# Doing suspect rows over in 96 columns, with more products on VectorE, and moving the flag and the last group into other places

## The chip, the core and the metric

The kernel runs on one core of one Trainium2 chip. The metric is the device time of one execution in microseconds. The engines are TensorE (PE in the profile; PEld is its loading of stationary operands), VectorE (DVE), ScalarE (ACT), GpSimd (POOL) and SyncE (SP), which here only starts DMAs. A "q" behind an engine's name (POOLq) marks its sequencer.

## The reference

`x` is 4096 x 128 in fp32, `adj` a 4096 x 4096 matrix of 0 and 1 with about 16 ones in a row, `W` 128 x 128, `a` 256 x 1. Two layers, each with a residual sum and a layer norm:

```
x = layernorm(x + max_over_neighbours(x, adj))          # 0 where a row has no neighbour
h = x @ W
e = leaky_relu((h @ a[:128])[:, None] + (h @ a[128:])[None, :], 0.2)
valid = (adj > 0) & (h.sum(axis=1) != 0)[None, :]
att = where(valid, softmax(where(valid, e, -1e9), axis=1), 0)
L = valid.sum(axis=1); top = att.max(axis=1)
w = where(att >= 1e-4, att, 0) * L[:, None]; w = where(top > 1e-4, w, 0)
x = layernorm(x + elu(h + w @ h))
```

## The kernel before

Each engine runs its own program, in the order in which it is written; engines wait for one another by semaphores only. The 4096 rows are 8 groups of 4 tiles of 128 rows, the 4096 columns 32 segments of 128.

The first stage (to about 700 us) turns `adj`, finds each row's neighbours, gathers them and takes the maximum, and makes the first layer's output. It is not touched by the change.

The attention stage goes through 48 parts of 6 or 4 segments (`ORDER`), each for one group of 512 rows, in a loop of steps that every engine's program has. In step i ScalarE makes the relu of 512 columns for each segment (L865), VectorE multiplies the part by the turned adjacency (`mask_piece`, L1694), and TensorE multiplies by `h` and sums over segments (`weigh`, L1236). After a group's last part VectorE takes the sums (`take_sums`, L1756 to L1778), then come a logarithm and an exponential on ScalarE, the residual sum, statistics, a square root on ScalarE (`deviation1`, L914), and the scaling (`finish`, L1817 and L1822), whose result SyncE stores (L574). These sums keep all weights, without the threshold of 1e-4. So each group also marks its suspects, rows in which a weight may lie below the threshold (`find_suspects`, `place_suspects`, `take_list`, L1786 to L1848). TensorE counts them (L1247 to L1252) and lists them (L1259); `base` is their number so far. Between table-based functions of different kinds (logarithm, exponential, square root) ScalarE has an ACT_TABLE_LOAD.

After the loop the suspects, up to 128, are done over exactly, as one tile:

- VectorE makes their indices and a diagonal of each row's constants (L1926 to L1941); GpSimd gathers their rows of `adj` in four quarters (L730) and their rows of the first layer's output (L735).
- TensorE spreads the constants over the partitions (L1305), ScalarE copies one half and takes the exponential of the other (L956, L957), VectorE multiplies them (L1944).
- For each of the 32 segments there are two products of 128 sources by 128 suspects, `ex_rise` and `ex_one`. VectorE makes those of the first quarter, 8 segments (L1959, L1960), ScalarE the 48 of the other three (L963, L964).
- VectorE takes the larger (L1968), zeroes what is below the threshold (L1970) and multiplies by the turned adjacency (L1976), a quarter at a time. TensorE turns the quarters (L1312) and multiplies with `h` (L1319), two instructions for each segment.
- VectorE and ScalarE make the output rows (L1995 to L2015), and GpSimd scatters them into `out` (L742), after it has waited for the stores of all groups.

Last comes the flag: VectorE reduces a number of counters to four columns (L2022 to L2046), TensorE sums them over the partitions (L1334), and VectorE makes one integer of them (L2048 to L2052). It says whether the fast way was allowed at all (not more than 128 suspects, among others). TensorE, VectorE, ScalarE and SyncE wait for the last store and for the flag, load it and branch over `dense()`, a slow program that is not run on these inputs. GpSimd waits for its store alone. Line 162, the start of the block, is the line of the closing instructions of all engines.

Of the kernel before, what the change touches and what calls it, by code (L numbers as in the profile page):

```python
# [11 lines left out]
P = 128  # L12
# [75 lines left out]
SHIFT_SLACK = 8.0  # L88
CHUNK = 32
# [56 lines left out]
class Tally:  # L146
# [10 lines left out]
    def after(self, n):  # L157
        self.eng.wait_ge(self.sem, n)


def build(nc, x, adj, W, a, out, adjT, x1_all, h_all, d_all, v_all):
    with ExitStack() as ctx:
# [134 lines left out]
        ex_one = adj_flat[:, 0:N].rearrange("p (s e) -> p s e", e=P)  # L297
        ex_rise = x_flat[:, 0:N].rearrange("p (s e) -> p s e", e=P)
        ex_rho = rho2[:, 0, 0:P]
        ex_inv = rho2[:, 0, P:2 * P]  # L300
# [208 lines left out]
        def _(sp):  # L509
# [238 lines left out]
        def _(act):  # L748
# [167 lines left out]
            for i in range(len(ORDER) + STEPS_AFTER):  # L916
# [39 lines left out]
            nc.scalar.copy(ex_inv, psS[:, 0, 0:P])  # L956
            nc.scalar.activation(ex_rho, psS[:, 0, P:2 * P], ACT.Exp, bias=cols[:, 3:4], scale=1.0 - ALPHA  # L957
# [36 lines left out]

            act.wait_ge(ex_stored, 16)
            act.wait_ge(flag_ready, 1)
            with act.If(act.value_load(flag_int[0:1, 0:1], min_val=0, max_val=1) > 0):
                dense()

        @block.tensor  # L1000
        def _(pe):
# [261 lines left out]
            for i in range(len(ORDER) + STEPS_AFTER):  # L1263
# [31 lines left out]
                for g in range(GROUPS):  # L1295
# [4 lines left out]
                    if i == ENDS[g] + 3:  # L1300
# [5 lines left out]
                             start=True, stop=True).then_inc(ex_spread, 1)  # L1306
            pe.wait_ge(u_ready, GROUPS)
# [24 lines left out]

            pe.wait_ge(flag_ready_cols, 1)
            nc.tensor.matmul(psC[:, 0:4], ones[:, :], flag_cols[:, :], start=True, stop=True).then_inc(flag_spread, 1)  # L1334
# [21 lines left out]

            pe.wait_ge(ex_stored, 16)
            pe.wait_ge(flag_ready, 1)
            with pe.If(pe.value_load(flag_int[0:1, 0:1], min_val=0, max_val=1) > 0):
                dense()  # L1360

        @block.vector
        def _(dve):
# [485 lines left out]

            for i in range(len(ORDER) + STEPS_AFTER):  # L1850
                if 0 < i < len(ORDER):
# [90 lines left out]
            finish(GROUPS - 1)  # L1942
# [6 lines left out]
            def of_sources(cols_of, c):  # L1949
                return cols_of[:, c * QUARTER:(c + 1) * QUARTER].unsqueeze(2).to_broadcast([P, QUARTER, P])  # L1950

            def of_rows(row):
                return row.unsqueeze(1).to_broadcast([P, QUARTER, P])

# [3 lines left out]
            def ex_products():  # L1958
                ex.mark(V.tensor_tensor(quarter(ex_rise, 0), of_rows(ex_rho), of_sources(rf_col[:, :], 0), ALU.mult))  # L1959
                ex.mark(V.tensor_tensor(quarter(ex_one, 0), of_rows(ex_inv), of_sources(h_f[:, :, ZCOL], 0), ALU.mult))  # L1960

            def ex_weights(c):
# [3 lines left out]
                else:  # L1966
# [6 lines left out]
            def ex_mask(c, done):  # L1973
                dve.wait_ge(ex_turned, c + 1)
                ex.after(done)
                V.tensor_tensor(quarter(ex_rise, c), quarter(ex_one, c), ex_turn_home[c], ALU.mult).then_inc(ex_w_ready, 1)  # L1976

            ex_products()
            ex_weights(0)
            done = [ex.n]  # L1980
            ex_weights(1)
# [8 lines left out]
            ex_mask(3, done[3])  # L1990
            a = ex.mark(V.tensor_tensor(exact_at[:, 3:4], ex_least[:, :], info[:, GATE_COL:GATE_COL + 1], ALU.mult))
# [25 lines left out]


            def check(i, *args, **kw):
                return mark(V.tensor_scalar(chk[:, i:i + 1], *args, **kw))  # L2020

            V.tensor_reduce(chk[:, 2:3], pick_count[:, :], AX.X, ALU.add)  # L2022
            V.tensor_reduce(chk[:, 3:4], list_sums[:, :, 0], AX.X, ALU.add)
            V.tensor_reduce(chk[:, 4:5], list_sums[:, :, 1], AX.X, ALU.add)
            V.tensor_reduce(chk[:, 10:11], rest_count[:, :], AX.X, ALU.add)
            V.tensor_reduce(chk[:, 5:6], over_sums[:, :], AX.X, ALU.add)
            V.tensor_reduce(chk[:, 7:8], deg[:, :], AX.X, ALU.min)
            V.tensor_scalar(junk[:, :, :].rearrange("p t c -> p (t c)")[:, 0:SEGS], h_seg[:, :, VCOL], 0.0, 0.0,
                            ALU.is_equal, ALU.add, accum_out=chk[:, 8:9])
            a = mark(V.tensor_scalar(chk[:, 0:1], chk[:, 0:1], D_RANGE, None, ALU.is_gt))  # L2030
            V.tensor_scalar(chk[:, 1:2], chk[:, 1:2], S_RANGE, None, ALU.is_gt)
            V.tensor_scalar(chk[:, 11:12], chk[:, 11:12], SHIFT_SLACK, None, ALU.is_gt)
            a = mark(V.tensor_scalar(chk[:, 9:10], base[:, 0:1], float(P), None, ALU.is_gt))
            after(a)
            a = mark(V.tensor_scalar(chk[:, 7:8], chk[:, 7:8], 0.5, None, ALU.is_lt))
            after(a)

            V.tensor_tensor(flag_cols[:, 0:1], chk[:, 3:4], chk[:, 10:11], ALU.subtract)
            V.tensor_scalar(flag_cols[:, 1:2], chk[:, 2:3], float(TILES * SEGS), None, ALU.add)
            V.tensor_tensor(chk[:, 4:5], chk[:, 4:5], chk[:, 5:6], ALU.add)  # L2040
            V.tensor_tensor(chk[:, 7:8], chk[:, 7:8], chk[:, 8:9], ALU.add)
            V.tensor_tensor(chk[:, 9:10], chk[:, 9:10], chk[:, 11:12], ALU.add)
            a = mark(V.tensor_tensor(chk[:, 0:1], chk[:, 0:1], chk[:, 1:2], ALU.add))
            after(a)
            V.tensor_tensor(flag_cols[:, 2:3], chk[:, 4:5], chk[:, 7:8], ALU.add)
            V.tensor_tensor(flag_cols[:, 3:4], chk[:, 0:1], chk[:, 9:10], ALU.add).then_inc(flag_ready_cols, 1)  # L2046
            dve.wait_ge(flag_spread, 1)
            V.tensor_scalar(flag[:, :], psC[:, 0:4], 0.0, None, ALU.not_equal).then_inc(flag_checked, 1)  # L2048
            dve.wait_ge(flag_checked, 1)
            V.reduce_max(flag1[:, :], flag[:, :], axis=AX.X).then_inc(flag_checked, 1)  # L2050
            dve.wait_ge(flag_checked, 2)
            V.tensor_copy(flag_int[:, :], flag1[:, :]).then_inc(flag_ready, 1)  # L2052
# [76 lines left out]

            dve.wait_ge(ex_stored, 16)  # L2130
            dve.wait_ge(flag_ready, 1)
# [26 lines left out]
```

## Time and profile before

| | |
|---|---|
| time, median of 3 runs | 944.92 us (943.18 to 947.7) |
| the profiled execution's own time | 951.18 us |
| its span, first to last instruction | 949.4 us |
| mean granted TensorE clock | 0.847 |
| TensorE busy | 725.3 us, 76% |
| VectorE busy | 586.1 us, 62% |
| ScalarE busy | 585.2 us, 62% |
| GpSimd busy | 329.9 us, 35% |

The shares of busy time are means over all stages. All of the change lies behind 820 us, and the chain of waits and the timelines of that stretch say what it touches. In a timeline's row the bracket behind an instruction is the idle time of its engine before it, and the engine and line that ended it. Start times count from the first instruction of the span.

### The profile page before, as it was taken

To read this page: it belongs to the slowest core of one execution; us is meant where nothing else is said; L and a number is where in the kernel's file an instruction comes from. 1 tells how busy PE (TensorE), PEld (TensorE's weight loads), DVE (VectorE), ACT (ScalarE), POOL (GpSimd) and SP (SyncE) were. 2 spreads that over 40 slices of the span, in tenths; PEclk is the share of its full clock that TensorE was granted. 3 is DMA by queue.
4 is the path that set the end of the run, shared out by engine and by line. 5 is a ranking of instruction groups with operands and counts; after the bars stand their busy time and mean duration, and the time that the engine had idled before them with its cause. 6 is when DMAs were issued, how large, how long until landed. Compare 5 with 4: busy or idle time off the path is not lost.

```text
span 949.4 us, 17279 instructions
## 1 busy us (share of the span) xinstructions
PE 725.3 (76%) x6605; PEld 529.3 (56%) x6675; DVE 586.1 (62%) x1319; ACT 585.2 (62%) x861; POOL 329.9 (35%) x310
## 2 busy tenths in 40 slices
PE   4999469659677946955966783688999798999843
PEld 2566236325334523632633441387999698999832
DVE  4668129337525724833752662499957699999673
ACT  5998248328425724822842653578785799999570
POOL 4101751761462374176157136406860000000020
PEclk9999669668957957976986795789999999999957
DMA  9977436444364434744536121222413123232030
GB/s 187 210 152 157 76 73 134 96 90 103 85 123 88 110 72 82 156 85 88 101 94 129 40 71 27 89 77 80 123 38 101 56 87 87 73 109 59 12 59 2
DMA packets 60512, 87.37 MB, mean 92 GB/s; under 512 B 7714, under 2 KB 33326, under 8 KB 60428
## 3 DMA queue, kind: packets, MB, share of 16 engines
q0 software_dynamic: 27328, 42.14, 26.2%
q1 hardware_dynamic: 33100, 44.10, 14.8%
q8 instruction: 55, 0.90, 0.4%
q14 instruction: 29, 0.24, 0.1%
HBM read 108.12 MB, written 21.04 MB: 136 GB/s over the span
## 4 chain that ended last, share of the span: by engine, by line
PE 35%; DVE 19%; another core or an unknown queue 19%; ACT 10%; issue 10%; POOL 5%; DMA 0%; POOLq 0%; DVEq 0%; ACTq 0%
PE psS L1046 13%; PE psA L1017 5%; PE psR L1027 5%; PE psR L1236 3%; DVE x_split L1694 3%; POOL G L699 3%; DVE acc L1447 3%; DVE adj_in L1694 3%; ACT hot L784 2%; ACT at_home L777 2%; PE psC L1061 2%; PE psC L1065 2%; ACT adj_in L865 1%; ACT x_split L865 1%
## 5 line engine op out<-in xcount | busy, mean ns | idle before, releaser
L1447 DVE TENSOR_TENSOR acc<-acc,psS 128x1024 f32<-128x1024 f32 x120 | 146.2, 1218 | 246.9 <-remote 161.2
L1046 PE MATMUL psS<-hot,x_split 128*128 128x512 bf16 x698 | 217.5, 418 | 51.3 <-issue 41.3
L784 ACT ACTIVATE hot<-psR,is_none 128x512 bf16<-128x512 f32 x256 | 168.6, 703 | 105.4 <-remote 71.9
L699 POOL DMA_INDIRECT G<-in_x_dram,idx x160 | 178.1, 1113 | 124.8 <-DVE idx L1537 78.5
L777 ACT ACTIVATE at_home<-psA 128x1024 fp8e4<-128x1024 bf16 x128 | 133.3, 1041 | 125.1 <-remote 89.9
L1046 PEld LDWEIGHTS psS<-hot,x_split 128*128 128x128 bf16 x768 | 77.3, 103 | 127.4 <-issue 65.9
L1017 PE MATMUL psA<-ident_bf,adj_in 128*128 128x128 bf16 x1024 | 93.5, 234 | 58.7 <-issue 31.4
L1027 PE MATMUL psR<-at_home,first 128*128 128x512 fp8e4 x256 | 106.4, 416 | 12.3 <-issue 8.7
L1017 PEld LDWEIGHTS psA<-ident_bf,adj_in 128*128 128x128 bf16 x1024 | 67.5, 104 | 73.8 <-issue 45.1
L1061 PEld LDWEIGHTS psC<-taken_book,hot 128*128 128x128 bf16 x1024 | 64.1, 100 | 75.9 <-issue 29.8
L708 POOL DMA_INDIRECT G<-in_x_dram,idx_extra x80 | 84.4, 1055 | 39.7 <-issue 22.6
L1694 DVE SCALAR_TENSOR_TENSOR x_split<-x_split,at_home 128x1024 f32<-128x1024 f32 (+2 forms) x36 | 72.7, 2049 | 11.9 <-ACT x_split L865 11.8
L1065 PE MATMUL psC<-codebook,at_home 128*128 128x13 bf16 x1024 | 65.0, 169 | 15.0 <-issue 15.0
L643 POOL DMA_DIRECT2D adj_in<-in_adj_dram x28 | 22.2, 794 | 152.7 <-PE psA L1017 135.7
L1694 DVE SCALAR_TENSOR_TENSOR adj_in<-adj_in,at_home 128x1024 f32<-128x1024 f32 (+2 forms) x40 | 73.2, 1860 | 1.9 <-ACT adj_in L865 1.9
L730 POOL DMA_INDIRECT adj_in<-in_adj_dram,exact_idx x4 | 3.9, 966 | 200.2 <-DVE exact_idx L1936 199.3
L1061 PE MATMUL psC<-taken_book,hot 128*128 128x13 bf16 x1024 | 66.7, 171 | 6.5 <-issue 6.1
L1236 PE MATMUL psR<-at_home,adj_in 128*128 128x130 f32 x416 | 50.4, 283 | 11.3 <-DVE adj_in L1694 11.3
L1236 PEld LDWEIGHTS psR<-at_home,adj_in 128*128 128x128 f32 x416 | 49.3, 198 | 12.5 <-issue 12.5
L865 ACT ACTIVATE x_split<-acc,minus,r_col 128x512 f32<-128x512 f32 x72 | 51.9, 801 | 6.0 <-PE psC L1236 6.0
L1065 PEld LDWEIGHTS psC<-codebook,at_home 128*128 128x128 fp8e4 x1024 | 45.4, 97 | 15.9 <-issue 15.9
L865 ACT ACTIVATE adj_in<-rho,minus,r_col 128x512 f32<-128x512 f32 x72 | 52.2, 803 | 3.3 <-PE psC L1236 3.2
(321 smaller groups left out, 1242.4 us busy)
## 6 DMA issues: line engine op xcount, KB each, us to landing
adj_in<-in_adj_dram POOLq DMA_DIRECT2D x28, 1024.0 KB, 10.8
adjT_dram<-at_home SPq DMA_DIRECT2D x32, 512.0 KB, 7.6
at_home<-adjT_dram SPq DMA_DIRECT2D x32, 384.0 KB
adj_in<-in_adj_dram POOLq DMA_DIRECT2D x8, 512.0 KB, 8.5
at_home<-adjT_dram SPq DMA_DIRECT2D x16, 256.0 KB
G<-in_x_dram,idx POOLq DMA_INDIRECT x160
own<-in_x_dram SPq DMA_DIRECT2D x8, 256.0 KB
x_dram<-x1w SPq DMA_DIRECT2D x8, 256.0 KB
```

The source lines that it names most:

```text
L699: pool.indirect_dma_start(out=G[:, k * GT + t, :], out_offset=None, in_=x, in_offset=bass.IndirectOffsetOnAxis(ap=idx[:, t, k:k + 1], axis=0),
L777: nc.scalar.copy(at[:, 2 * u:2 * u + 2, :], turn_home, saturate=True).then_inc(at_ready, 1)
L784: nc.scalar.activation(hot[:, n % 4, :], psR[:, n % 2, :], ACT.Relu, bias=is_none[:, :]).then_inc(hot_ready, 1)
L865: nc.scalar.activation(home[:, s - s0, :], rho[g % 4], ACT.Relu, bias=minus1[:, :], scale=r_col[:, s:s + 1]).then_inc(relu_ready, 1)
L1017: mm = nc.tensor.transpose(turn_home[:, i, t * P:(t + 1) * P], adj_in[:, k, t, at_col:at_col + SEG], ident_bf[:, :])
L1027: nc.tensor.matmul(psR[:, n % 2, :], first[:, :], at[:, n % SEGS, :], start=True, stop=True).then_inc(ranked, 1)
L1046: mm = nc.tensor.matmul(psS[:, b, s % 2 * ROWS:(s % 2 + 1) * ROWS], x_split[:, k, s, :], hot[:, n % 4, :], start=(k == 0), stop=(k == 2))
L1061: mm = nc.tensor.matmul(code_home[:, t, j, :], hot[:, n % 4, t * P:(t + 1) * P], taken_book[:, :], start=False, stop=False, skip_group_che ...
L1065: mm = nc.tensor.matmul(code_home[:, t, j, :], at[:, s, t * P:(t + 1) * P], codebook[:, :], start=False, stop=True, skip_group_check=True)
L1236: mm = nc.tensor.matmul(sums_of(g, t)[:, 0:D + 2], home[:, s - s0, t * P:(t + 1) * P], h_f[:, s, :], start=(s == 0 and starts(g, t)), stop ...
L1447: V.tensor_tensor(acc_flat, acc_flat, psS[:, b, :], ALU.max).then_inc(free[b], 1)
L1694: mask = V.scalar_tensor_tensor(out=home[:, s0:s1, :], in0=home[:, s0:s1, :], scalar=1.0, in1=ring[:, s0:s1, :], op0=ALU.add, op1=ALU.mult)
```

## The change

The rows done over are kept in 96 columns in place of 128 (`REDO`): products, maxima, selections, masks and the multiplies' stationary operand. The gathers still fetch 128 rows. VectorE makes the products of the first 12 segments (`BY_VECTOR`), ScalarE those of the other 20. The flag's comparison of `base` is with 96.

ScalarE's square root of the last group stands behind its products, and that group's `finish` on VectorE behind the last mask. The flag's reductions (`flag_parts`) stand in front of step 36 of the attention loop, its last column (`flag_sums`) where the last group's `finish` was, TensorE's sum behind L1305, and VectorE's last three flag operations (`find_flag`) behind the last mask. The four engines load the flag before they wait for the last store.

```diff
+REDO = 96
+BY_VECTOR = 12
@@ the four engines' ends (SyncE's shown)
+            sp.wait_ge(flag_ready, 1)
+            flagged = sp.value_load(flag_int[0:1, 0:1], min_val=0, max_val=1)
             sp.wait_ge(ex_stored, 16)
-            sp.wait_ge(flag_ready, 1)
-            with sp.If(sp.value_load(flag_int[0:1, 0:1], min_val=0, max_val=1) > 0):
+            with sp.If(flagged > 0):
@@ ScalarE
-                    if i == NORM[g] - 1:
+                    if i == NORM[g] - 1 and g < GROUPS - 1:
                         deviation1(g)
...
-            nc.scalar.copy(ex_inv, psS[:, 0, 0:P])
+            nc.scalar.copy(ex_inv, psS[:, 0, 0:REDO])
...
-                for s in range(c * QUARTER, (c + 1) * QUARTER):
+                for s in range(max(c * QUARTER, BY_VECTOR), (c + 1) * QUARTER):
...
+            deviation1(GROUPS - 1)
@@ TensorE
+            pe.wait_ge(flag_ready_cols, 1)
+            nc.tensor.matmul(psS[:, 1, 0:4], ones[:, :], flag_cols[:, :], start=True, stop=True).then_inc(flag_spread, 1)
             pe.wait_ge(u_ready, GROUPS)
...
-                    mm = nc.tensor.matmul(psR[:, 0, 0:D], ex_rise[:, s, :], h_seg[:, s, 0:D], start=(s == 0),
+                    mm = nc.tensor.matmul(psR[0:REDO, 0, 0:D], ex_rise[:, s, :], h_seg[:, s, 0:D], start=(s == 0),
@@ VectorE
+            def flag_parts():
...
+                V.tensor_reduce(chk[:, 2:3], pick_count[:, :], AX.X, ALU.add)
...     (6 reductions, 1 with an accumulator, 4 comparisons, 7 sums; 3 waits on its own results)
+            def flag_sums():
+                V.scalar_tensor_tensor(out=flag_cols[:, 3:4], in0=base[:, 0:1], scalar=float(REDO), in1=chk[:, 0:1],
+                                       op0=ALU.is_gt, op1=ALU.add).then_inc(flag_ready_cols, 1)
+            def find_flag():
...     (wait for TensorE's sum; comparison, maximum, conversion)
             for i in range(len(ORDER) + STEPS_AFTER):
+                if i == 36:
+                    flag_parts()
                 if 0 < i < len(ORDER):
                     for n in range(len(pieces(i))):
                         mask_piece(i, n)
...
-            finish(GROUPS - 1)
+            flag_sums()
...
-            ex_products()
+            ex_products(0, QUARTER)
             ex_weights(0)
             done = [ex.n]
+            ex_products(QUARTER, BY_VECTOR)
             ex_weights(1)
...
             ex_mask(3, done[3])
+            find_flag()
+            finish(GROUPS - 1)
             a = ex.mark(V.tensor_tensor(exact_at[:, 3:4], ex_least[:, :], info[:, GATE_COL:GATE_COL + 1], ALU.mult))
```

## Rows read from the trace of the kernel before

**Rows 1.** Chain of waits, 826 to 868 us: start, us, engine, tile, line.

```profile
826.07 0.42 DVE G L1778
...
844.58 0.44 DVE G L1777
...
856.53 4.25 ACT x_split L865 x6
...
866.64 0.16 DVE base L1841
```

**Rows 2.** Timeline of TensorE, 800 to 905 us, rows with idle before.

```profile
832.46 1.16 PE L1259 MATMUL psS<-h_seg,C 128*128 128x134 f32 x8 [2.85 <-DVE base L1841]
866.94 1.16 PE L1259 MATMUL psS<-h_seg,C 128*128 128x134 f32 x8 [0.87 <-DVE base L1841]
901.45 0.18 PE L1247 MATMUL psS<-suspect,two_ones 128*128 128x5 bf16 x1 [3.62 <-DVE suspect L1794]
```

**Rows 3.** Timelines from 849 us, ScalarE's rows: relus, table load, first and last product.

```profile
849.28 5.74 ACT L865 ACTIVATE adj_in<-acc,minus,r_col 128x512 f32<-128x512 f32 x8
...
908.96 1.28 ACT L957 ACT_TABLE_LOAD   x1
...
911.10 0.40 ACT L963 ACTIVATE adj_in<-rho,at_home 128x128 f32<-128x128 f32 x1 [0.48 <-DVEq L1946]
...
924.84 0.38 ACT L964 ACTIVATE x_split<-rho,rf_col 128x128 f32<-128x128 f32 x1
```

**Rows 4.** Timeline of VectorE, 905 to 931 us.

```profile
907.50 1.12 DVE L1822 TENSOR_SCALAR G<-G,mv,rstd 128x128 f32<-128x128 f32 x4
...
911.09 1.23 DVE L1959 TENSOR_TENSOR x_split<-rho,rf_col 128x1024 f32<-128x1024 f32 x1
912.24 1.22 DVE L1960 TENSOR_TENSOR adj_in<-rho,at_home 128x1024 f32<-128x1024 f32 x1
913.49 1.23 DVE L1968 TENSOR_TENSOR x_split<-x_split,adj_in 128x1024 f32<-128x1024 f32 x1
...
918.31 1.21 DVE L1976 TENSOR_TENSOR x_split<-adj_in,psA 128x1024 f32<-128x1024 f32 x1
...
925.26 1.23 DVE L1968 TENSOR_TENSOR x_split<-x_split,adj_in 128x1024 f32<-128x1024 f32 x1 [1.06 <-ACT x_split L964]
...
928.79 1.22 DVE L1976 TENSOR_TENSOR x_split<-adj_in,psS 128x1024 f32<-128x1024 f32 x1
```

**Rows 5.** Timeline of TensorE, 919 to 935 us.

```profile
919.58 3.41 PE L1319 MATMUL psR<-h_seg,x_split 128*128 128x128 f32 x16 [2.79 <-DVE x_split L1976]
...
924.26 2.05 PE L1319 MATMUL psR<-h_seg,x_split 128*128 128x128 f32 x16 [0.82 <-DVE x_split L1976]
926.15 0.61 PE L1312 MATMUL psS<-ident_bf,adj_in 128*128 128x128 bf16 x8
928.93 5.46 PE L1319 MATMUL psR<-h_seg,x_split 128*128 128x128 f32 x32 [2.17 <-DVE x_split L1976]
```

**Rows 6.** Busy time by stretch; PEclk is the granted clock.

```profile
919.60:922.40 2.80, 2.80 (x13) 2.80 (x14) 1.78 (x2) 2.80 (x11) 0.00 (x0) 0.50 0.00 0
...
929.40:932.70 3.30, 3.30 (x18) 3.30 (x17) 0.68 (x2) 0.00 (x0) 0.00 (x0) 0.50 0.00 0
```

**Rows 7.** Timeline of 894 to 949.5 us: last result, first and last flag part.

```profile
937.40 0.35 DVE L2015 TENSOR_SCALAR gmax<-G,mv,rstd 128x128 f32<-128x128 f32 x1
937.66 0.18 DVE L2022 TENSOR_REDUCE chk<-pick_count 128x1 f32<-128x32 f32 x1
...
939.43 0.15 DVE L2046 TENSOR_TENSOR flag_cols<-chk 128x1 f32<-128x1 f32 x1
```

**Rows 8.** Line 162's instructions (ns min/median/max, start), and landings of the groups' stores (L574).

```profile
L162 POOLq DRAIN  x1: 8152/8152/8152, 941.0 to 941.0; - x1
...
DMA to landing us min/median/max: 2.4/2.5/2.6
```

**Rows 9.** Group of multiplies with 10 moved columns: busy us, mean ns.

```profile
L1087 PE MATMUL psS<-listed,C 128*128 128x10 f32 x64 | 14.6, 338 | 2.3 <-issue 1.9
```

More of the change, by code:

```diff
@@ L993, in dense @@
                     nc.scalar.sqrt(d_std, d_mv[:, 1:2]).then_inc(e_std_ready, 1)
+            act.wait_ge(flag_ready, 1)
+            flagged = act.value_load(flag_int[0:1, 0:1], min_val=0, max_val=1)
             act.wait_ge(ex_stored, 16)
[L996 to L997 removed]
+            with act.If(flagged > 0):
                 dense()
@@ L1355, in dense @@
                     mm.then_inc(e_sum_ready, 1)
+            pe.wait_ge(flag_ready, 1)
+            flagged = pe.value_load(flag_int[0:1, 0:1], min_val=0, max_val=1)
             pe.wait_ge(ex_stored, 16)
-            pe.wait_ge(flag_ready, 1)
-            with pe.If(pe.value_load(flag_int[0:1, 0:1], min_val=0, max_val=1) > 0):
+            with pe.If(flagged > 0):
                 dense()
@@ L1848, in take_list, with check @@
                     V.tensor_copy(info, psS[:, 1, 8:8 + HPAD]).then_inc(suspects_taken, 1)
+            def flag_parts():
+                def check(i, *args, **kw):
+                    return mark(V.tensor_scalar(chk[:, i:i + 1], *args, **kw))
+                V.tensor_reduce(chk[:, 2:3], pick_count[:, :], AX.X, ALU.add)
+                V.tensor_reduce(chk[:, 3:4], list_sums[:, :, 0], AX.X, ALU.add)
+                V.tensor_reduce(chk[:, 4:5], list_sums[:, :, 1], AX.X, ALU.add)
+                V.tensor_reduce(chk[:, 10:11], rest_count[:, :], AX.X, ALU.add)
+                V.tensor_reduce(chk[:, 5:6], over_sums[:, :], AX.X, ALU.add)
+                V.tensor_reduce(chk[:, 7:8], deg[:, :], AX.X, ALU.min)
+                V.tensor_scalar(junk[:, :, :].rearrange("p t c -> p (t c)")[:, 0:SEGS], h_seg[:, :, VCOL], 0.0, 0.0,
+                                ALU.is_equal, ALU.add, accum_out=chk[:, 8:9])
+                check(0, chk[:, 0:1], D_RANGE, None, ALU.is_gt)
+                check(1, chk[:, 1:2], S_RANGE, None, ALU.is_gt)
+                a = check(11, chk[:, 11:12], SHIFT_SLACK, None, ALU.is_gt)
+                after(a)
+                a = check(7, chk[:, 7:8], 0.5, None, ALU.is_lt)
+                after(a)
+                V.tensor_tensor(flag_cols[:, 0:1], chk[:, 3:4], chk[:, 10:11], ALU.subtract)
+                V.tensor_scalar(flag_cols[:, 1:2], chk[:, 2:3], float(TILES * SEGS), None, ALU.add)
+                V.tensor_tensor(chk[:, 4:5], chk[:, 4:5], chk[:, 5:6], ALU.add)
+                V.tensor_tensor(chk[:, 7:8], chk[:, 7:8], chk[:, 8:9], ALU.add)
+                a = mark(V.tensor_tensor(chk[:, 0:1], chk[:, 0:1], chk[:, 1:2], ALU.add))
+                after(a)
+                V.tensor_tensor(flag_cols[:, 2:3], chk[:, 4:5], chk[:, 7:8], ALU.add)
+                mark(V.tensor_tensor(chk[:, 0:1], chk[:, 0:1], chk[:, 11:12], ALU.add))
@@ new lines, in flag_sums @@
+            def flag_sums():
+                V.scalar_tensor_tensor(out=flag_cols[:, 3:4], in0=base[:, 0:1], scalar=float(REDO), in1=chk[:, 0:1],
+                                       op0=ALU.is_gt, op1=ALU.add).then_inc(flag_ready_cols, 1)
+            def find_flag():
+                dve.wait_ge(flag_spread, 1)
+                V.tensor_scalar(flag[:, :], psS[:, 1, 0:4], 0.0, None, ALU.not_equal).then_inc(flag_checked, 1)
+                dve.wait_ge(flag_checked, 1)
+                V.reduce_max(flag1[:, :], flag[:, :], axis=AX.X).then_inc(flag_checked, 1)
+                dve.wait_ge(flag_checked, 2)
+                V.tensor_copy(flag_int[:, :], flag1[:, :]).then_inc(flag_ready, 1)
@@ L2027, in _ @@
[L2027 to L2052, printed above, removed]
             def dense_max(t):
@@ L2128, in dense @@
                     dense_attend(t)
+            dve.wait_ge(flag_ready, 1)
+            flagged = dve.value_load(flag_int[0:1, 0:1], min_val=0, max_val=1)
             dve.wait_ge(ex_stored, 16)
-            dve.wait_ge(flag_ready, 1)
-            with dve.If(dve.value_load(flag_int[0:1, 0:1], min_val=0, max_val=1) > 0):
+            with dve.If(flagged > 0):
                 dense()
```

37 lines of the change are left out of this document (14 added, 23 removed).

## The prediction

> **What bounds the kernel now.** I read the chain of waits first, because it says which engine each stretch hangs on. Through the sixth group of the attention stage it runs on VectorE from 826.07 without a hole until 844.58, crosses to ScalarE, comes back to VectorE and reaches TensorE at 866.94 [rows 1, 2]. The timeline of TensorE shows the same from the other side: it stood still for 2.85 us before 832.46 and for 0.87 us before 866.94, both times for VectorE's `base` [rows 2]; from there it multiplies to 901.45 - 3.62 = 897.8, the next pause in that view. So between 826 and 867 a microsecond more on VectorE is a microsecond more at the end.
>
> Next the timelines of the last 45 us, where rows are done over. ScalarE makes 48 products, 911.10 to 925.23, and between them and the matrix of ones stands a table load of 1.28 us and an exponential [rows 3]. VectorE waits for ScalarE's products (1.06 us before 925.26) and hands the last mask over at 928.79 + 1.22 [rows 4]. TensorE works in bursts: 16 multiplies in 3.41 us, 16 in 2.05, 32 in 5.46, the last ending at 934.39 [rows 5]. Its granted clock was 0.50 in the first burst and 0.50 again in most of the last, the level of 1.2 GHz, against the 1.00 that the 2.05 us imply [rows 6]. Then a short chain makes the result at 937.75 [rows 7], the last store goes out, and GpSimd's closing DRAIN takes 8.15 us to the end of the span [rows 8]. The flag's parts (to 939.6) lie beside the store and that DRAIN.
>
> **Term 1: the flag's parts in step 36, +1.7 us.** At the end they run from 937.66 to 939.43 + 0.08 = 1.85 us in 21 records [rows 7]. The change keeps 19 of them at this place (the comparison of `base` and one addition are merged elsewhere), with as many waits: 1.85 x 19/21 = 1.67, or 1.71 if the two that go are the short ones of 0.07. I take 1.7. The place is the start of step 36, behind L1778 at 826.07 and ahead of the mask that the chain follows [rows 1]. VectorE has no idle there, and neither do ScalarE's and TensorE's next steps swallow it: ScalarE's exponential at 845 waits for VectorE's 844.58, the relu of 856.53 follows it, and TensorE has only its pause of 0.87 us, which is for the same VectorE and shifts with it. Bounds: 0, if some wait absorbs it; 3.4, if it makes TensorE's pause of 2.85 us long enough to add a second slow stretch. Taken away at the end it gives nothing, because the DRAIN covers it.
>
> **Term 2: the square root of the last group moves behind the products, -1.35 us.** ScalarE now goes from that group's exponential straight to the copy and the exponential of the rows done over, so the table load of 908.96 has no reason left, and the exponential behind it starts 1.28 us earlier (-1.3 with the gap) [rows 3]; 96 instead of 128 columns in copy, exponential and product take some 0.1 more off. The products start at 909.71 on the old time axis on both engines. The table loads that come in their place (square root after the products, exponential after it) stand in ScalarE's wait from 920 to 927. Bounds: -1.3, and 0 if a load stays there. The normalisation of the last group, 1.12 us and a reciprocal on VectorE [rows 4], was itself inside the wait for ScalarE; moving it gains nothing there.
>
> **Term 3: the products and masks, then TensorE.** ScalarE: 8 relus of 512 columns take 5.74 us, so (5.74 - 0.80)/7 = 0.706 apart, and the products of 128 are (924.84 - 911.10)/47 = 0.292 apart [rows 3]; that is 1.08 ns a column, and 96 columns give 0.258. It now makes 40 instead of 48: 909.71 + 39 x 0.258 + 0.35 = 920.1 (before 925.2). VectorE: operations of 1024 elements follow one another at 1.15 if independent and 1.25 if the second waits for the first [rows 4]; with 1.04 ns for each element fewer (1.22 us for 1024 less the fixed part), 768 elements give 0.88 and 0.99, 384 give 0.48 and 0.58. In program order: two products 0.88 + 0.99, maximum 0.99, selection 0.89, two added products of four segments 0.48 + 0.58, maximum 0.99, selection 0.89 = 6.69. The first mask starts at 909.71 + 6.69 = 916.4, before 918.31. The second mask starts at 919.2; the third pair waits a moment for ScalarE's 920.1, and the third mask starts at 922.0.
>
> TensorE can start on the first quarter at 916.4 + 0.95 + 0.05 = 917.4, before 919.58. From there it no longer waits: the later masks are ready before it. Its work at full clock is four quarters of 1.79 (16 x 0.112, from 2.05 less the tail of the last) and two turns of 0.45 (0.61 less the tail) [rows 5], 8.06 us; at half clock 3.41 each, 15.3 in all. Before, the clock rose 2.9 us after the first burst began [rows 5, 6], and fell again after the pause of 2.17 us ahead of 928.93, which cost the last burst about 1.7 us. With no pause it should rise once and stay. I let it rise 3.7 us after the start, since one case shows 2.9 and nothing ties the rise to the kernel's own time: 917.4 + 3.7 + (8.06 - 3.7 x 0.525) = 927.2. With 2.9 it is 926.8, with 6.3 it is 928.5, and with a clock that stays at half 932.7. Before it was 934.4: -7.2, bounds -7.6 and -1.7. Term 2 is inside this number.
>
> The columns of the stationary operand, 96 for 128, I price at nothing: the moved columns stay 128. The multiplies with 10 moved columns took 14.6/64 = 0.23 us each [rows 9], no less than the 0.13 to 0.21 of those with 128 [rows 5], so the rows leave open which side sets the pace; -25% is the other end, some -1.2 us before VectorE's own work becomes the bound.
> The Trainium skill (TensorE: Matmul & The Clock Gate, "LDWEIGHTS (loading the stationary operand)") says that loading time goes with the number of weight columns alone. If that set the pace here the sum would be that -1.2 us further down; with 10 moved columns costing what 128 cost, the trace does not contradict it, and it does not show it for 96.
>
> **Term 4: flag and last group in the wait for TensorE, 0.** After the fourth mask (about 924.2) VectorE does three flag operations (0.6) and the last group's reciprocal and scaling (0.2 + 1.12), to 926.3. TensorE's last quarter takes at least 1.8 us from the same mask, so they are covered by a few tenths; without the cover they would cost at most 2. Behind them the result waits. The group's store now leaves near 926.2 instead of 908.64 and lands 2.5 us later [rows 8], at 928.7; GpSimd, which waits for it, needs it at 927.2 + 3.35 = 930.5. Margin 1.8 us.
>
> **Term 5: the flag loaded ahead of the wait for the store, 0.** Four engines load the flag, compare and branch, and all of it lies beside GpSimd's DRAIN, which starts at 941.0 and alone reaches 949.15 of the 949.4 [rows 8]. GpSimd does not look at the flag, its program is unchanged, and I keep the 8.15; what is taken from the other engines does not reach the end. Bounds: 0 and, if the loads were in the way of the DRAIN, -0.5.
>
> **Sum.** +1.7 - 7.2 = -5.5 us: 951.18 becomes 945.7 in a profiled execution. The runs without a profile have their median at 944.92, 6.3 lower; I take the same difference off: 939.4.
>
> **Rivals.** *The flag's parts are absorbed*: somewhere behind step 36 a wait swallows 1.7 us. For it speaks that TensorE, not VectorE, is busy nearly all of 867 to 898; against it the unbroken chain and two pauses for VectorE. -7.2: 937.7. *Narrow weights are cheap*: loading paces the multiplies; -6.7: 938.2. *The clock stays down* (the slower side): TensorE, idle 1.7 us longer at 832 and started from rest at 917.4, is granted 0.50 for all of the last 15.3 us and one stretch more at 834. Then the tail gives -1.7, the flag's parts cost 1.7, and the stretch (1.7 of which the pause at 866 takes back 0.87) costs 0.8: 945.7, slower than before. It decides the sign from a last multiply at 932.7, on the old axis, onwards; against it speaks that each longer burst so far got its clock back. *96 columns cost what 128 do*: fixed costs rule, the first mask stays at 918.3, the last multiply at 929.4: -3.3, 941.6. The 0.29 against 0.71 us on ScalarE speak against it. *More than 96 suspects* would raise the flag and run the slow program, far outside every number here. The trace cannot show how many there are; the listing rule of L1786 to L1794 worked out on the reference's inputs gives 47, so I give it no chance.
>
> **Chances.** Forecast 0.63, absorbed 0.08, narrow weights 0.11, clock down 0.07, columns not cheaper 0.05, something not named 0.06. A measurement of this kernel tells about 0.5%, 4.7 us, from nothing: faster by more than that means under 940.2. Three quarters of the forecast's own spread (938 to 941.2) and the two rivals below lie there: 0.64. Within 0.5%: 0.30, the rest of the forecast, the columns and most of the clock case. Slower by over 0.5%: 0.06. Range 936.6 to 943.4.
>
> **What would show it.** TensorE's pause ahead of 832 grows from 2.85 to 4.5 us and everything to the last group is 1.7 later; no table load ahead of the exponential of the rows done over; products 0.26 apart on ScalarE; TensorE without a pause over 0.3 us from the first quarter to the last; from the first product to the last multiply 17.5 us (before 23.3); VectorE waiting less than 1 us for that multiply; the DRAIN again near 8.15. Wrong would make it: a mask of step 36 not later than before, a clock of 0.50 beyond 6 us of that burst, GpSimd waiting for the last group's store, or a DRAIN of another length.

## The result, and the profile after

The changed kernel takes 941.82 us in the median of 20 runs (938.68 to 945.45), the kernel before 945.12 us in 20 runs beside it (941.7 to 947.82). The ratio is 0.9967 [0.9955, 0.998]: 3.3 us less, a third of a per cent. The forecast was 939.4 us with 936.6 to 943.4 around it, 5.5 us less. So the time lies in the range, but less than 0.5% from the kernel before, the side that was given a chance of 0.30 and not of 0.64. The same two kernels compared on another chip gave 0.9976 [0.9948, 1.0005], and a third comparison 0.9967 [0.9949, 0.9985].

The profiled execution took 942.50 us (span 940.6, mean granted clock 0.847), which is 8.7 us under the profiled 951.18 of before. That difference can't be read as the gain. Step 36, where the first edit sits, began at 826.07 us before [rows 1] and begins at 822.39 now, and nothing ahead of it was changed: 3.7 of the 8.7 us are the two executions, not the two kernels. From that row to the end of the span it was 949.4 - 826.07 = 123.3 us and is 940.6 - 822.39 = 118.2. These 5.1 us are what the two traces say of the change.

First VectorE's timeline at step 36, which answers to [rows 1]. The 18 instructions of the flag's parts stand between L1784 and the mask of L1700; `base` comes 7.81 us behind L1784 now.

```profile
822.39 0.42 DVE L1784 TENSOR_SCALAR G<-G 128x512 f32<-128x512 f32 x1
822.72 0.18 DVE L1862 TENSOR_REDUCE chk<-pick_count 128x1 f32<-128x32 f32 x1
...
824.36 0.15 DVE L1884 TENSOR_TENSOR chk<-chk 128x1 f32<-128x1 f32 x1
824.43 3.35 DVE L1700 SCALAR_TENSOR_TENSOR adj_in<-adj_in,at_home 128x3072 f32<-128x3072 f32 x1
...
830.20 0.15 DVE L1847 TENSOR_TENSOR base<-base,psS 128x1 f32<-128x1 f32 x1
```

From 822.72 to 824.43 are 1.71 us. TensorE's timeline of 800 to 905 us answers to [rows 2]: the list of the group whose `base` it is starts 830.49 - 822.39 = 8.10 us behind the row of step 36 (6.39 before), the first pause for `base` has grown from 2.85 to 3.68, the second is 0.87 as before.

```profile
830.49 1.60 PE L1265 MATMUL psS<-h_seg,C 128*128 128x134 f32 x8 [3.68 <-DVE base L1847]
...
864.97 1.16 PE L1265 MATMUL psS<-h_seg,C 128*128 128x134 f32 x8 [0.87 <-DVE base L1847]
```

Now the timeline of all engines from 902 to 941 us, where the rows are done over; it answers to [rows 3, 4, 5, 7].

```profile
906.87 0.35 ACT L961 ACTIVATE rho<-psS,cols 128x96 f32<-128x96 f32 x1
907.65 0.96 DVE L2010 TENSOR_TENSOR x_split<-rho,rf_col 128x768 f32<-128x768 f32 x1
907.66 0.37 ACT L967 ACTIVATE adj_in<-rho,at_home 128x96 f32<-128x96 f32 x1 [0.44 <-DVEq L1997]
...
911.38 0.55 DVE L2010 TENSOR_TENSOR x_split<-rho,rf_col 128x384 f32<-128x384 f32 x1
...
914.38 0.95 DVE L2027 TENSOR_TENSOR x_split<-adj_in,psA 128x768 f32<-128x768 f32 x1
...
915.38 3.73 PE L1327 MATMUL psR<-h_seg,x_split 128*96 128x128 f32 x16 [2.37 <-DVE x_split L2027]
...
918.03 0.36 ACT L968 ACTIVATE x_split<-rho,rf_col 128x96 f32<-128x96 f32 x1
918.41 1.28 ACT L918 ACT_TABLE_LOAD   x1
918.42 0.96 DVE L2019 TENSOR_TENSOR x_split<-x_split,adj_in 128x768 f32<-128x768 f32 x1 [0.37 <-ACT x_split L968]
...
919.76 1.96 PE L1327 MATMUL psR<-h_seg,x_split 128*96 128x128 f32 x16
...
922.00 3.69 PE L1327 MATMUL psR<-h_seg,x_split 128*96 128x128 f32 x32
922.20 0.95 DVE L2027 TENSOR_TENSOR x_split<-adj_in,psS 128x768 f32<-128x768 f32 x1 [0.97 <-PE psS L1320]
923.08 0.15 DVE L1893 TENSOR_SCALAR flag<-psS 128x4 f32<-128x4 f32 x1
...
923.73 1.12 DVE L1828 TENSOR_SCALAR G<-G,mv,rstd 128x128 f32<-128x128 f32 x4
...
925.79 0.35 DVE L2049 SCALAR_TENSOR_TENSOR G<-psR,exact_at,gmax 128x128 f32<-128x128 f32 x1 [0.88 <-PE psR L1327]
...
928.69 0.34 DVE L2069 TENSOR_SCALAR gmax<-G,mv,rstd 128x128 f32<-128x128 f32 x1
```

No table load stands ahead of the exponential of 906.87. The 40 products of ScalarE follow one another at (918.03 - 907.66)/39 = 0.266 us and end at 918.39. From the first product to the first multiply it is 7.72 us (8.48 before [rows 3, 5]), from there to the last multiply's end, 922.00 + 3.69 = 925.69, another 10.31 (14.81 before). TensorE has one wait for a mask, the one ahead of its first burst. Its granted clock, in the busy time by stretch (columns: us; busy us and count of PE, PEld, DVE, ACT, POOL; PEclk; DMA share; GB/s), answers to [rows 6]; the first row is the stretch behind the pause of 3.68 us:

```profile
831.10:834.50 3.40, 3.40 (x18) 3.40 (x18) 3.19 (x15) 3.38 (x6) 0.00 (x0) 0.51 0.74 226
...
915.40:919.70 4.30, 4.30 (x24) 4.23 (x25) 3.86 (x5) 4.27 (x13) 0.00 (x0) 0.50 0.01 4
919.90:925.60 5.70, 5.70 (x57) 5.56 (x55) 3.94 (x12) 1.29 (x2) 0.00 (x0) 1.00 0.00 0
```

The second half of the multiplies runs at 1.00, where before most of the last burst had 0.50. Last the closing instructions (line 165 now, columns as in [rows 8]):

```profile
L165 POOLq DRAIN  x1: 8152/8152/8152, 932.3 to 932.3; - x1
L165 SPq DRAIN  x1: 7/7/7, 932.3 to 932.3; - x1
L165 PEldq DRAIN  x1: 56/56/56, 932.5 to 932.5; - x1
```

GpSimd's DRAIN is as long as before and ends the span at 932.3 + 8.15 = 940.4 of 940.6.

### The profile page after: what moved, and what is told of

It is laid out like the page before. It is cut to its first block, busy times and chain, and to the rows that moved or that the text cites. A ratio compares the mean times of both kernels' runs of the same rounds, so it can differ in the third digit from the quotient of the medians.

```text
span 940.6 us, 17269 instructions
## 1 busy us (share of the span) xinstructions
PE 727.2 (77%) x6605; PEld 529.2 (56%) x6675; DVE 582.9 (62%) x1320; ACT 581.4 (62%) x853; POOL 333.7 (35%) x310
## 3 DMA queue, kind: packets, MB, share of 16 engines
q1 hardware_dynamic: 33100, 44.10, 14.7%
## 4 chain that ended last, share of the span: by engine, by line
PE 40%; another core or an unknown queue 21%; DVE 17%; ACT 8%; issue 8%; POOL 5%; DMA 0%; POOLq 0%; DVEq 0%; ACTq 0%
PE psS L1052 14%; PE psR L1242 5%; PE psR L1033 5%; PE psA L1023 5%; DVE acc L1453 3%; POOL G L703 3%; DVE x_split L1700 3%; ACT at_home L781 2%; ACT hot L788 2%; PE psC L1067 2%; PE psC L1071 2%; DVE adj_in L1700 2%; ACT adj_in L869 2%; ACT x_split L869 1%
## 5 line engine op out<-in xcount | busy, mean ns | idle before, releaser
L712 POOL DMA_INDIRECT G<-in_x_dram,idx_extra x80 | 88.0, 1100 | 40.1 <-issue 22.2
L1700 DVE SCALAR_TENSOR_TENSOR x_split<-x_split,at_home 128x1024 f32<-128x1024 f32 (+2 forms) x36 | 72.7, 2049 | 12.6 <-ACT x_split L869 12.5
L1700 DVE SCALAR_TENSOR_TENSOR adj_in<-adj_in,at_home 128x1024 f32<-128x1024 f32 (+2 forms) x40 | 73.2, 1858 | 1.9 <-ACT adj_in L869 1.9
L1242 PE MATMUL psR<-at_home,adj_in 128*128 128x130 f32 x416 | 51.2, 285 | 6.5 <-DVE adj_in L1700 6.5
L1242 PEld LDWEIGHTS psR<-at_home,adj_in 128*128 128x128 f32 x416 | 50.1, 200 | 7.6 <-issue 7.6
```

The source lines that it names most:

```text
L1242: mm = nc.tensor.matmul(sums_of(g, t)[:, 0:D + 2], home[:, s - s0, t * P:(t + 1) * P], h_f[:, s, :], start=(s == 0 and starts(g, t)), stop ...
L1700: mask = V.scalar_tensor_tensor(out=home[:, s0:s1, :], in0=home[:, s0:s1, :], scalar=1.0, in1=ring[:, s0:s1, :], op0=ALU.add, op1=ALU.mult)
```

## The experiments

To compare executions whose first stage took differently long I use three stretches of each trace: A, from step 36 (the start of L1778 or L1784) to the last multiply of the last group; B, from there to the first product; C, from the first product to the last of the 64 multiplies with `h`. Behind C all the profiles have 14.7 us (6.57 to the DRAIN, and the DRAIN) and 0.2 for the closing instructions. Before, A was 71.76, B 13.27, C 23.29 [rows 1 to 5]. The changed kernel has 73.47, 11.81 and 18.03.

**Both kernels again.** The changed kernel twice more and the kernel before once more, each with a profile.

> The changed kernel once more, for another profile and to be compared with the others on one chip. Theory A (step 36 costs 1.7 us, the rows done over give back 6 to 7, and the trace of before had a slow last burst of TensorE that most executions do not have): about 3.5 us under before in the median, VectorE's L1784 of step 35 to the span's end again 118.2 +- 1.2 us, the difference to before being spread over the last 50 us. Theory B (something ahead of step 36 has become slower by 1.5 to 2 us): the same median, but the start of step 36 is late against before in more than one profile.

> The kernel before, unchanged: a measurement of what the comparison itself gives, and a second profile of it. From L1778 of step 35 to the end of the span 123.3 us in the first profile. Theory A (the profile's 5.3 us are what the change is worth, and a comparison of some 20 runs can miss it by 2): ratio 1.000 within 0.0025, 123.3 +- 0.5 us in the profile. Theory C (the comparison favours the kernel before by some 2 us, as four kernels in a row fell short of their profiles by 1.6 to 3.4 us): ratio about 1.002. Rival D (before's last burst of multiplies is usually 1.7 us shorter than in its one profile): the profile shows the burst without its slow stretch.

> The changed kernel, for a tighter comparison with the kernel before. The profiles so far say 121.7 to 123.3 us from step 35 to the end for before, 117.6 and 118.3 for the changed kernel: 4.5 us apart on average, ratio 0.9952. Theory A: the comparison falls between 0.993 and 0.997. Theory B (the changed kernel loses 1.5 us or more somewhere ahead of step 36): 0.997 or more again.

Measured: 930.43 against 932.67 us (0.9976 [0.9948, 1.0005], another chip, on which both kernels are faster); before against itself 945.25 and 944.68, 0.9999 [0.998, 1.0018]; 941.56 against 945.14, 0.9967 [0.9949, 0.9985]. The second trace of the kernel before has A 71.75, B 13.30 but C 21.67, 1.62 us shorter. Its timeline of TensorE shows where:

```profile
912.82 3.78 PE L1319 MATMUL psR<-h_seg,x_split 128*128 128x128 f32 x16 [2.70 <-DVE x_split L1976]
...
917.45 2.30 PE L1319 MATMUL psR<-h_seg,x_split 128*128 128x128 f32 x16
...
922.13 3.84 PE L1319 MATMUL psR<-h_seg,x_split 128*128 128x128 f32 x32 [1.93 <-DVE x_split L1976]
```

The last 32 multiplies take 3.84 us, not 5.46 [rows 5]: the granted clock stayed at 1.00 through the pause of 1.93 us, while in the trace that I predicted from it fell after one of 2.17. The three traces of the changed kernel have C 18.03, 17.36 and 18.61; none has a second slow stretch there. So of the 5.1 us that two single traces show, 1.6 belong to which execution of the kernel before was profiled.

**The flag's parts in step 49.**

```diff
-                if i == 36:
+                if i == 49:
                     flag_parts()
```

> The changed kernel with the flag's parts ahead of the last group's sums (step 49), where VectorE stood idle for 3.28 us waiting for TensorE. Theory A: 1.7 us less than the changed kernel, some 5 us under before (ratio 0.995), TensorE's pause ahead of L1265 in the middle of the stage back at about 2.9 us, VectorE's wait before L1762 of the last group 1.7 us shorter. Rival (absorbed: the 1.7 us on VectorE in step 36 are swallowed further on): no difference to the changed kernel.

Measured 927.56 against 932.67, 0.9958 [0.9931, 0.9985]; the changed kernel on the same chip had 930.43, 2.9 us more, of which the stretches account for 1.7; the rest is inside the intervals. In the trace A is 71.75, the value of before, and B and C are those of the changed kernel (11.79 and 18.18). VectorE's timeline shows the cover at the new place (step 49 comes just ahead of the last group's sums):

```profile
875.61 0.29 DVE L1852 TENSOR_TENSOR gmax<-gmax,psS 128x134 f32<-128x134 f32 x1 [2.85 <-PE psS L1265]
875.82 0.18 DVE L1862 TENSOR_REDUCE chk<-pick_count 128x1 f32<-128x32 f32 x1
...
877.46 0.15 DVE L1884 TENSOR_TENSOR chk<-chk 128x1 f32<-128x1 f32 x1
879.19 0.23 DVE L1762 TENSOR_SCALAR lnrho<-h_seg,cols 128x4 f32<-128x4 f32 x1 [1.57 <-PE psR L1242]
```

Behind the same instructions VectorE still waits 1.57 us for TensorE. What the edit costs depends on its place alone: all of 1.72 us in step 36, nothing here.

**The flag's parts in step 36, and nothing else of the change.**

```diff
+                if i == 36:
+                    flag_parts()
...
-            (the same reductions, comparisons and sums behind L2015)
+            flag_sums()
```

> The kernel before, with nothing changed but the flag's parts, which stand in step 36 (its last column, sum and integer stay at the end). Theory A: 1.7 us slower than before (ratio 1.0018). Rival (absorbed): 1.0000. Rival (the parts taken away at the end shorten the end): 1.8 us back, so 1.0000 too, but with the closing DRAIN starting earlier after the store's issue, which the profile would show.

Measured 935.97 against 932.67, 1.0035 [1.0007, 1.0063]: slower, with the 1.7 us (1.0018) inside the interval. A is 73.47, B and C are those of before (13.27 and 23.30). From the last multiply to the DRAIN it is 6.56 us as before, so taking the flag's parts away at the end gives nothing. Here the last 32 multiplies took 5.47 us, with the clock at 0.66 and 0.71 in the two halves of the burst:

```profile
915.65 5.47 PE L1319 MATMUL psR<-h_seg,x_split 128*128 128x128 f32 x32 [2.18 <-DVE x_split L2012]
```

That is the second trace of three with this arrangement of the tail in which the clock fell there.

**The square root back ahead of the products.**

```diff
-                    if i == NORM[g] - 1 and g < GROUPS - 1:
+                    if i == NORM[g] - 1:
                         deviation1(g)
...
-            deviation1(GROUPS - 1)
```

> The changed kernel with the last group's square root back in the loop, ahead of the exponential of the rows done over. Theory A: the table load of 1.28 us is back on the path between L960 and L961, and both engines' products start 1.3 us later: 1.3 us slower than the changed kernel. Rival (TensorE's clock sets the length of the tail, and starting later only shifts it against the clock's steps): under 0.7 us.

Measured 929.78 against 932.67, 0.9987 [0.9959, 1.0016], not to be told from the changed kernel's 0.9976 (a comparison's ratio is not the quotient of its two medians; that would be 0.9969 here, and 0.9976 for the changed kernel). The trace tells it apart: B is 13.18 in place of 11.81, and ScalarE's timeline has the load back between copy and exponential.

```profile
896.54 0.24 ACT L960 COPY rho<-psS 128x96 f32<-128x96 f32 x1 [2.42 <-PE psS L1310]
896.78 1.28 ACT L961 ACT_TABLE_LOAD   x1
898.08 0.34 ACT L961 ACTIVATE rho<-psS,cols 128x96 f32<-128x96 f32 x1
```

**ScalarE makes 48 products again (96 columns kept), and: 128 columns again (12 segments on VectorE kept).**

```diff
-BY_VECTOR = 12
+BY_VECTOR = 8
...
-            ex_products(QUARTER, BY_VECTOR)
```

```diff
-REDO = 96
+REDO = 128
```

> The changed kernel with VectorE making the products of 8 segments again and ScalarE those of 24, still in 96 columns. From the first product: first multiply at 6.7 us instead of 7.7, but ScalarE ends at 12.8 instead of 10.8, the last mask starts at 15.6 and the last multiply ends at 19.3 to 19.8 instead of 17.4 to 18.0: 1.5 to 2 us slower than the changed kernel. Rival (TensorE sets the pace from its first multiply on, so that starting 1.0 us earlier wins): 17.0.

> The changed kernel with 128 columns, VectorE still with 12 segments. First multiply 9.8 us after the first product instead of 7.7, last multiply's end at 19.9 to 20.3 instead of 17.4 to 18.0: 2.1 to 2.6 us slower than the changed kernel. If narrower stationary operands were loaded faster, the 64 multiplies here would be 0.112 us apart at full clock and those of the changed kernel 0.084; if not, both 0.112.

Measured 943.01 and 943.51 against 944.68: 0.9982 [0.9958, 1.0005] and 0.9982 [0.9961, 1.0003], intervals that also hold the changed kernel's 0.9967, so only the traces tell these kernels from it. C is 19.49 with 48 products and 20.74 with 128 columns. With 48 products the first multiply comes 7.26 us behind the first product (7.72 with 40; 6.7 was expected), the two added products on VectorE being gone, but VectorE waits three times for ScalarE (0.58, 1.43 and 1.43 us), and TensorE 1.22 us for the third mask. With 128 columns it is the first mask that is late: the first multiply comes 9.85 us behind the first product. So each half alone brings C to 19.49 or 20.74, the two together to 18.00 in the mean of three traces, from 21.67 or 23.29 with neither; since the clock rises at a different moment in each of these traces, tenths of these differences mean nothing. The trace of the second also measures the narrow stationary operand, against the 3.69 us above for the same 32 multiplies at the same clock:

```profile
923.47 3.84 PE L1327 MATMUL psR<-h_seg,x_split 128*128 128x128 f32 x32 [0.49 <-DVE x_split L2027]
```

**TensorE kept at the full clock.** 50 multiplies of 512 columns whose result nobody reads fill its waits from the last group on.

```diff
+            def keep_warm(n):
+                for _ in range(n):
+                    nc.tensor.matmul(psT[:, 0, :], ident_bf[:, :], hot[:, 0, :], start=True, stop=True)
...
+            keep_warm(14)     # ahead of the last group's count of suspects
+            keep_warm(6)      # ahead of its list
+            keep_warm(7)      # ahead of the spread of the constants
+            keep_warm(11)     # ahead of the first turn
+            keep_warm(4)      # between the first turns
+            keep_warm(8)      # ahead of the first burst
```

> The changed kernel with 50 multiplies of 512 columns that nobody reads, put into TensorE's waits between the last group's last multiply and the first multiply of the rows done over (14, 6, 7, 11, 4, 8 in six places). Theory (the slow clock after that pause costs 1.0 us in L1265, 0.6 in L1311 and 1.5 us in the last burst): L1265 in 1.1 instead of 2.12 us, first product 10.2 instead of 11.8 us after the last group's last multiply, the 64 multiplies over 8.7 us instead of 9.6 to 10.5; 2.5 to 3.5 us faster than the changed kernel. Rival (the added multiplies run at the slow clock and stand in the way of the real ones): no gain or a loss of up to 3 us.

Measured 940.64 against 944.68, 0.9955 [0.9933, 0.9976], 4.0 us under before where the changed kernel is 3.3 to 3.6 under it; expected were 2.5 to 3.5 us beyond it. The clock did what it was to do. The busy time by stretch has PEclk 1.00 all through, and TensorE's timeline shows what the time turned into:

```profile
904.00:912.00 8.00, 5.64 (x38) 2.71 (x37) 7.17 (x10) 7.56 (x29) 4.76 (x5) 1.00 0.85 136
912.60:922.00 9.40, 8.36 (x80) 7.99 (x80) 7.93 (x16) 5.78 (x15) 0.00 (x0) 1.00 0.01 2
```

```profile
912.60 1.99 PE L1336 MATMUL psR<-h_seg,x_split 128*96 128x128 f32 x16
...
915.33 1.99 PE L1336 MATMUL psR<-h_seg,x_split 128*96 128x128 f32 x16 [0.29 <-DVE x_split L2039]
...
918.51 3.74 PE L1336 MATMUL psR<-h_seg,x_split 128*96 128x128 f32 x32 [0.75 <-DVE x_split L2039]
```

The first burst is 1.7 us shorter, and TensorE then waits for the masks. From the first multiply to the last it is 9.64 us, exactly that of the second trace of the changed kernel, whose clock rose 2.8 us into the burst. VectorE, whose timeline has one wait of 0.37 us between 904.9 and the last mask's end at 919.3, sets this stretch. A first burst at the slow clock is covered by that when the clock rises after 2.8 us; in the two traces in which it rose after 4.4 and 5.6 us the multiplies took 10.31 and 10.89 us. B fell only by 0.5 us (11.28), since most of it, too, is VectorE's own small operations: the chain of waits runs on VectorE from 893.65 to 903.2 but for one short step on TensorE (0.3 us).

**The flag loaded behind the wait for the store again.**

```diff
-            sp.wait_ge(flag_ready, 1)
-            flagged = sp.value_load(flag_int[0:1, 0:1], min_val=0, max_val=1)
             sp.wait_ge(ex_stored, 16)
+            sp.wait_ge(flag_ready, 1)
+            flagged = sp.value_load(flag_int[0:1, 0:1], min_val=0, max_val=1)
```

(and so on ScalarE, TensorE and VectorE)

> The changed kernel with the flag loaded behind the wait for the last store, as before the change. Theory: GpSimd's DRAIN of 8.15 us alone sets the end, so nothing changes; from the last multiply to the start of the DRAIN 6.57 us, the DRAIN 8.15, while the other four engines end about 1 us later. Rival (the load is on the path): 0.5 to 1 us slower.

Measured 940.96 against 945.14, 0.9952 [0.993, 0.9974], where the changed kernel had 941.56. The four engines reach their DRAINs about 1 us later, from 931.5 on, and GpSimd's is as it was:

```profile
L165 POOLq DRAIN  x1: 8152/8152/8152, 930.6 to 930.6; - x1
L165 SPq DRAIN  x1: 7/7/7, 931.5 to 931.5; - x1
L165 ACTq DRAIN  x1: 81/81/81, 931.7 to 931.7; - x1
```

**What the experiments point to.** The flag's parts in step 49 with 64 columns, first alone, then with TensorE kept busy. 64 columns hold 64 suspects, and the flag's comparison goes with them.

```diff
-REDO = 96
+REDO = 64
...
-                if i == 36:
+                if i == 49:
```

> The changed kernel with the flag's parts in step 49 and 64 columns (the listing rule gives 47 suspects on these inputs). From the first product: first multiply at 5.9 us (the second turned quarter then sets it, not the mask), TensorE without a pause from there, last multiply at 16 to 17 instead of 17.4 to 18; with the 1.7 us of step 36, 114.2 to 115.2 us from step 35 to the end, 3 us under the changed kernel. If the width of the stationary operand set the pace, the multiplies would be half as far apart and the end 2 to 3 us earlier still.

> The same with the multiplies that keep TensorE's clock up, in five places (14, 6, 7, 11, 4; none ahead of the first multiply). Theory: with VectorE's part shorter, TensorE sets the end of the burst, and now the clock counts: first multiply at 5.9, last at 14.0 us after the first product; 112.0 us from step 35 to the end, ratio to before about 0.989. Rival (the masks still set the pace, as in the kernel with these multiplies and 96 columns): 114 or more.

Measured 937.41 and 936.71 against 945.14: 0.9925 [0.9905, 0.9945] and 0.9918 [0.9899, 0.9937], faster than the changed kernel by 4.2 and 4.9 us. A is 71.77 and 71.75, C 15.46 for both. The first expected 16 to 17 us for C and 3 us under the changed kernel, and does better; the second expected 14.0, and gets nothing in C from the clock. Once more the full clock alone gives little (B 11.18 for 11.72). VectorE is no longer what the second half waits for: it waits itself, 1.80 us, for ScalarE's products, whose 64 columns still start 0.239 us apart ((914.61 - 905.29)/39), for 0.266 with 96.

```profile
914.97 0.69 DVE L2019 TENSOR_TENSOR x_split<-x_split,adj_in 128x512 f32<-128x512 f32 x1 [1.80 <-ACT x_split L968]
```

## Why the prediction was right in its parts and too large in its sum

*Term 1, +1.7: right.* 1.71 us in VectorE's rows, A longer by 1.70 to 1.77 in the nine traces with the edit and by at most 0.01 in those without. The rival in which they are absorbed is gone, and so is the upper bound of 3.4: other traces of the changed kernel do have the longer slow stretch (in the second one a pause of 4.56 us, then 0.50 over 6.6 us), yet A stays 73.5, because the second pause, 0.87 us of waiting for VectorE, shrinks to nothing and takes it back. TensorE's timeline and the busy time by stretch of that second trace:

```profile
817.47 2.12 PE L1265 MATMUL psS<-h_seg,C 128*128 128x134 f32 x8 [4.56 <-DVE base L1847]
```

```profile
816.60:823.20 6.60, 5.73 (x26) 5.76 (x27) 6.36 (x18) 6.57 (x11) 0.00 (x0) 0.50 0.57 159
```

The other way round, the kernel with the flag in step 49 and 64 columns had 1.00 through the whole of A, and its A is 71.77. The text had that credit, but as half of the price; it was all of it. The pause of 4.5 us that the text announced is the 4.56 of those traces; in the trace above TensorE came 0.9 us later to it, and it is 3.68.

*Term 2, -1.35: right.* B fell by 1.46, and with the square root back it rose by 1.37.

*Term 3, the pipeline: right to half a microsecond.* Expected 17.5 us from the first product to the last multiply, 18.03 measured, and 17.36 and 18.61 in the other two traces. ScalarE's products of 96 columns are 0.266 us apart, not 0.258: the 1.08 ns a column had been taken between two different operations, the relu of 512 columns and the product of 128, while the products alone (0.292, 0.266 and 0.239 us for 128, 96 and 64 columns) give 0.83. So VectorE waits 0.37 us for the third quarter. The first mask starts 6.72 us behind the first product (6.69 in the working), the first multiply 7.72 (7.7). The spread of the total comes from when the clock rises: 4.4, 2.8 and 5.6 us behind the first multiply, where I had taken 3.7. The remainder of the step, that TensorE "from there no longer waits", held only because the first burst was slow; at the full clock, in the kernel with the added multiplies, it waits 1.04 us for masks.

*Narrow weights: rightly priced at nothing.* 32 multiplies took 3.84 us with 128 stationary columns, 3.69 to 3.74 with 96 and 3.71 with 64, all at the full clock: 4% at most, where the other end was 25%, and nothing from 96 to 64. The Trainium skill's rule (TensorE: Matmul & The Clock Gate, "LDWEIGHTS (loading the stationary operand)"), that loading goes with the weight columns, does not set the pace of these multiplies. The loading itself did get shorter: in the last 32 multiplies, at the full clock, one load's record has 192 ns with 128 columns, 162 with 96 and 136 with 64. The 0.23 us of the multiplies with 10 moved columns [rows 9] could not tell this: where that trace was looked at (343.9 to 346.5 us) its granted clock was 0.50, and 128 moved columns take 0.21 us at that clock.

*Terms 4 and 5, 0: right.* VectorE is done with flag and last group at 924.91 and waits 0.88 us for TensorE. The group's store is issued at 924.88 and lands 2.3 us later, while GpSimd gets the result that it scatters at 929.0. Loading the flag later changed nothing that can be measured.

*The sum, -5.5: the step that failed is the one that took the tail of one profiled execution for the kernel's usual one.* "It fell again after the pause of 2.17 us ahead of 928.93, which cost the last burst about 1.7 us" is true of that execution, and the term of -7.2 counts those 1.7 us as gained in every run. The second trace of the kernel before has no such stretch, and its C is 1.62 us less. So the term was mis-sized: B + C fell by 6.7 us between the two traces that are compared above, but only by 5.2 from the second trace of before (34.97) to the mean of the three of the changed kernel (29.80).

Of three traces with that tail two have the stretch, so A + B + C before is on average (2 x 108.3 + 106.7)/3 = 107.8 us (the experiment with the flag's parts in step 36 counted with the A of before); after it is 73.5 + 11.8 + 18.0 = 103.3. That is 4.5 us, of which the comparisons show 3.3 (and 2.2 and 3.6 in the other two). The other 1.2 us I can't place. 4.5 us lies just outside the interval of the first comparison (0.998 to 0.9955, 1.9 to 4.3 us) and inside those of the other two (up to 4.9 and 4.8). Without the slow stretch before is 106.7, and the difference 3.4: the clock may fall in few of the unprofiled runs. That was not measured, so how much of the shortfall is this stretch stays open.

*The absolute time.* 939.4 was 945.7 less the 6.3 us between the profiled execution and the median of before. Most of these 6.3 us belonged to the first stage of that execution. From the first multiply of the attention stage (L1236, L1242) to step 36 all 14 traces have 204.8 to 205.5 us, but this multiply itself starts at 613.5 to 617.8 us (mean 615.6) in eight traces of one chip, at 602.5 to 606.9 in four of another, at 616.9 in the first trace of the changed kernel and at 621.2 in the one that I predicted from; the chip of these two is not on record. Against the eight it is 5.6 us late. The timelines of the kernel before and of its copy:

```profile
621.22 4.02 PE L1236 MATMUL psR<-at_home,adj_in 128*128 128x130 f32 x17 [10.87 <-DVE adj_in L1694]
```

```profile
614.40 7.16 PE L1236 MATMUL psR<-at_home,adj_in 128*128 128x130 f32 x48 [6.32 <-DVE adj_in L1694]
```

Taking the same difference off was the right move for that reason; that the result is off by 2.4 us is the sum's 2.2 and 0.2 of the baseline.

*The rivals.* The clock did not stay down, and 96 columns are cheaper than 128. "Absorbed" and "narrow weights" would both have given more than the forecast and both are refuted by rows. The time measured is the one that the rival "96 columns cost what 128 do" gives, 941.6, with a mechanism that did not occur: a total alone would have named the wrong cause. That 941.82 still lies in the range, with a sum 2.2 us too large, is owed to the width of the range and not to the working.

## What to carry to other kernels

Where one trace shows a stretch at the lower clock in one burst and not in its neighbours, price the change with it and without it, for it may be gone in the next execution of the same kernel (here 1.6 us of the 5.1 that two traces promised). A microsecond of side work is free only behind a wait on its own engine: look for the bracket in that engine's rows, and put the work there (here thirteen steps later). And when an upstream engine is sped up, check the next one at both clocks, since the faster clock only moves the wait.

## What was not expected of the hardware

- The kernel before fell to the lower clock behind a pause of 2.17 us (and of 2.18 in the experiment with its tail), and held 1.00 behind one of 1.93 in its copy. Three cases are no rule.
- The clock rose 1.9 to 5.8 us behind the first multiply with `h` in the twelve traces without added multiplies. Three executions of the changed kernel itself had 2.8, 4.4 and 5.6. No run here shows what sets it.
- With TensorE at 1.00 from 893 us on the multiplies with `h` took 9.64 us, as long as in a trace in which the first 2.8 us of them had 0.50: VectorE's operations of 768 elements, 0.87 to 0.99 us apart, set the pace.
- The start of the first attention multiply varies by 4.3 us between the eight executions on one chip, the 205 us from there to step 36 by 0.7 in all 14.
